# Gathers on GpSimd spaced by a written strip of zeros instead of by ties to the other engines

**Profile.** The page is one execution under the profiler, slowest core; times in us unless marked ns, Lnnn a source line. Parts: engine busy times, 40 slices in busy tenths (PEclk is TensorE's granted clock), DMA queues, the critical chain, the costliest instruction groups (busy, mean ns, idle before and its releaser), DMA issues. The chain is left out here.

```text
span 5749.8 us, 159851 instructions
## 1 busy us (share of the span) xinstructions
PE 5004.9 (87%) x49582; PEld 3401.6 (59%) x49582; DVE 4398.4 (76%) x13500; ACT 2285.9 (40%) x5686; POOL 3133.3 (54%) x3144
## 2 busy tenths in 40 slices
PE   3699888889998988738996999998899996899995
PEld 1355555555555555426775677774577774577773
DVE  7577777777777777788996888884688886788886
ACT  3433333333333333324443444445444444444442
POOL 2477777777777777560000656550555552555551
PEclk9666776776667666557776999999999998999997
DMA  3544444444444444343334434343433435543436
GB/s 127 158 118 115 119 120 118 120 119 117 116 114 120 118 118 116 95 134 104 92 92 119 125 118 118 116 112 108 137 117 117 117 117 133 157 117 117 117 117 163
DMA packets 541998, 688.37 MB, mean 120 GB/s; under 512 B 217072, under 2 KB 427905, under 8 KB 541722
## 3 DMA queue, kind: packets, MB, share of 16 engines
q0 software_dynamic: 140208, 338.71, 21.6%
q1 hardware_dynamic: 401692, 348.45, 20.6%
HBM read 619.25 MB, written 67.52 MB: 119 GB/s over the span
## 5 line engine op out<-in xcount | busy, mean ns | idle before, releaser
L744 POOL DMA_INDIRECT at_kv<-kv_tab,at_idx x1568 | 1602.8, 1022 | 536.9 <-issue 378.1
L2254 ACT ACTIVATE ag_msg<-ag_pair 128x768 bf16<-128x768 f32 x1200 | 940.2, 809 | 1306.5 <-PE ag_pair L2184 1305.5
L2193 PE MATMUL ag_sum<-ag_hot,ag_msg 128*128 128x240 bf16 x10800 | 1265.5, 267 | 1.3 <-DVE ag_msg L2123 1.3
L2193 PEld LDWEIGHTS ag_sum<-ag_hot,ag_msg 128*128 128x128 bf16 x10800 | 983.1, 98 | 332.2 <-issue 286.2
L2068 POOL DMA_INDIRECT ag_spill<-g_tab,ag_idx x600 | 582.0, 970 | 1086.3 <-DMA ag_idx<-spill_tab 578.5
L2075 POOL DMA_INDIRECT ag_spill<-g_tab,ag_idx x750 | 712.6, 950 | 348.4 <-PE ag_pair L2184 203.0
L2106 DVE TENSOR_SCALAR ag_hot<-iota_win,ag_node 128x240 bf16<-128x240 bf16 x4350 | 900.7, 294 | 0.0
L2184 PE MATMUL ag_pair<-xs,ag_pick 128*32 128x384 bf16 x14400 | 755.0, 330 | 62.7 <-DVE ag_pick L2096 62.4
L2123 DVE CAST ag_msg<-ag_pair 128x768 bf16<-128x768 f32 x600 | 571.9, 953 | 135.8 <-PE ag_pair L2184 125.9
L2184 PEld LDWEIGHTS ag_pair<-xs,ag_pick 128*32 128x32 bf16 x14400 | 302.3, 96 | 320.2 <-issue 149.4
L2096 DVE TENSOR_SCALAR ag_pick<-ag_pick,iota_p 128x1024 bf16<-128x1024 bf16 x450 | 217.4, 483 | 287.9 <-DMA ag_pick<-slot_tab 287.9
(11 more groups left out here) (330 smaller groups left out, 8126.3 us busy)
## 6 DMA issues: line engine op xcount, KB each, us to landing
ag_pick<-slot_tab SPq DMA_DIRECT2D x150, 768.0 KB
rk_hi_bc<-hi_tab SPq DMA_DIRECT2D x50, 896.0 KB
at_attr<-attr SPq DMA_DIRECT2D x196, 128.0 KB
at_qd<-q_tab SPq DMA_DIRECT2D x1568, 12.0 KB
at_kv<-kv_tab,at_idx POOLq DMA_INDIRECT x1568, 2.9
ag_spill<-g_tab,ag_idx POOLq DMA_INDIRECT x1350
tr_dv<-dinv_tab SPq DMA_DIRECT2D x72, 256.0 KB
g_tab<-xs SPq DMA_DIRECT2D x48, 384.0 KB
```

Source lines behind the costliest of these rows:

```text
L744: nc.gpsimd.indirect_dma_start(kv[:, s.slot, ch, :], None, env["kv_tab"], bass.IndirectOffsetOnAxis(ap=idx[:, s.slot, ch:ch + 1], axis=0)) ...
L2193: last = nc.tensor.matmul(sum_ps[k][:, 0:WIN], row[:, part * DIM:(part + 1) * DIM], hot[:, k, ch, :], start=first and part == 0, stop=end ...
L2254: nc.scalar.activation(msg[:, p % 4, :, :], pair_ps[p % 3][:, :, 0:3 * DIM], ACT.Copy).then_inc(copied[p], 1)
```

**Timings so far.**

| what | value |
|---|---|
| device time, median of 3 (lowest to highest) | 5768.05 us (5753.15 to 5779.09) |
| profiled execution, its own time | 5751.54 us |
| profiled execution, span of the trace | 5749.8 us |
| mean granted clock of TensorE, share of full speed | 0.813 |
| busy: TensorE matmul / VectorE / ScalarE / GpSimd | 5004.9 / 4398.4 / 2285.9 / 3133.3 us |
| gathers in attention (line 744) | 1568, mean 1022 ns |
| gathers in aggregation (lines 2068 and 2075) | 600, mean 970 ns, and 750, mean 950 ns |

**Task.**

```python
h = relu(layernorm(x))
q, k, v = h @ Wq.T, h @ Wk.T, h @ Wv.T          # 12500 x 8 heads x 16
scores = einsum('ehc,ehc->eh', q[dst], k[src]) / sqrt(16) + edge_attr @ We.T
ex     = exp(scores - segment_max(scores, dst)[dst])
alpha  = ex / segment_sum(ex, dst)[dst]
x = x + segment_sum(v[src] * alpha[:, :, None], dst)
...
h = relu(layernorm(x))
for W, b, g, beta in three_layers:               # 128->256->128->128
    h = segment_sum((h @ W)[src] * norm[:, None], dst) + b
    h = batch_norm(relu(h) or h, g, beta)        # no relu in the last layer
x = x + h
```

**Modification.** The waits on other engines that spaced the gathers are removed. Behind each gather GpSimd writes 448 zeros of float32 into each of eight partitions of a scratch tile that nothing reads; two such strips are used in turn. Gather number n waits for a count that says that strip n - 2 has been written. The waits that protect the slots are kept, and so is all other work.

```diff
+REST = 448
 ...
 (attend)
+        rest = tile("rest", [HEADS, 2, REST])
 ...
-                def pace(s, ch):
-                    if ch == 0:
-                        s.freed(pool, bc_read[0], 3)
-                    if ch == 1:
-                        s.freed(pool, md_made, 3)
-                    if ch == 2:
-                        s.freed(pool, prod_made, 2)
-                    if ch == 3:
-                        s.freed(pool, near_read, 3)
-                    if ch == 4:
-                        s.freed(pool, qk_made, 2)
-                    if ch == 5:
-                        s.freed(pool, m_kept, 3)
-                    if ch == 6 and not (isinstance(s.n, int) and s.n < 4):
-                        pool.wait_ge(added, 2 * (s.nth - 4))
-                    if ch == 7:
-                        s.freed(pool, msg_made, 3)
-
                 def gather(s):
                     pool.wait_ge(idx_in[s.slot], 16 * s.use)
                     s.freed(pool, msg_made, SLOTS)
                     for ch in range(C):
-                        pace(s, ch)
+                        if not (isinstance(s.n, int) and s.n * C + ch < 2):
+                            pool.wait_ge(rested, C * s.nth - (C + 1 - ch))
                         alone(pool)
                         nc.gpsimd.indirect_dma_start(
                             kv[:, s.slot, ch, :], None, env["kv_tab"],
                             bass.IndirectOffsetOnAxis(ap=idx[:, s.slot, ch:ch + 1], axis=0)
                         ).then_inc(kv_in[s.slot][ch], 16)
+                        nc.gpsimd.memset(rest[:, ch % 2, :], 0.0).then_inc(rested, 1)
 ...
 (aggregate)
+        rest = tile("rest", [HEADS, 2, REST])
 ...
                 for o in range(TAIL_C):
-                    s.freed(pool, picked[(1, 2, 3, 5)[o]], 1)
+                    if not (isinstance(s.n, int) and s.n * GATHER_C + o < 2):
+                        pool.wait_ge(rested, GATHER_C * s.nth - (GATHER_C + 1 - o))
                     alone(pool)
                     nc.gpsimd.indirect_dma_start(
                         spill[:, k, o, :], None, table,
                         bass.IndirectOffsetOnAxis(ap=idx[:, k, o:o + 1], axis=0)).then_inc(tail_in[k], 16)
+                    nc.gpsimd.memset(rest[:, (k + o) % 2, :], 0.0).then_inc(rested, 1)
                 s.freed(pool, summed, 2)
                 for o in range(TAIL_C, GATHER_C):
-                    s.freed(pool, picked[(6, 7, 8, 10, 11)[o - TAIL_C]], 1)
+                    if not (isinstance(s.n, int) and s.n * GATHER_C + o < 2):
+                        pool.wait_ge(rested, GATHER_C * s.nth - (GATHER_C + 1 - o))
                     alone(pool)
                     nc.gpsimd.indirect_dma_start(
                         spill[:, k, o, :], None, table,
                         bass.IndirectOffsetOnAxis(ap=idx[:, k, o:o + 1], axis=0)).then_inc(spill_in[k], 16)
+                    nc.gpsimd.memset(rest[:, (k + o) % 2, :], 0.0).then_inc(rested, 1)
```

More of the change, by code:

```diff
@@ L646, in attend @@
         hot_widened, place_cast = sem("hot_widened"), sem("place_cast")
+        rested = sem("rested")
         (hot_made, hot_turned, hot_copied, place_made, place_turned, place_copied, bias_made, q_spread, prod_made,
@@ L2000, in aggregate @@
         copied = [sem(f"copied{k}") for k in range(PAIRS)]
-        summed, added, tail_made, tail_summed = (sem(s) for s in ("summed", "added", "tail_made", "tail_summed"))
+        summed, added, tail_made, tail_summed, rested = (sem(s) for s in ("summed", "added", "tail_made", "tail_summed",
+                                                                          "rested"))
         (late_in, late_row_in, late_hot_made, late_to_made, late_summed, late_done, late_set, late_moved) = (
```

**Forecast.** GpSimd's pace of gathers was to bound attention: 1602.8 us of gathers, 753 us of strips and half of 470 us of gaps make 2591 us, 451 more; aggregation adds nothing. Forecast 6200 us, range 5930 to 6480.

**Outcome.** Change in run time: +7.8%.

| | before | after |
|---|---|---|
| device time, median of 8 runs (lowest to highest) | 5765.83 us (5753.15 to 5779.09) | 6215.41 us (6210.76 to 6218.19) |
| span of the profiled execution | 5749.8 us | 6213.9 us |
| attention: first to last gather | 219.8 to 2354.3: 2134.5 us | 220.7 to 2747.4: 2526.7 us |
| aggregation with its transforms: first to last gather | 3164.4 to 5640.8: 2476.4 us | 3551.8 to 6109.6: 2557.8 us |

The kernel became slower: the ratio is 1.0777, with a 95% interval of 1.0764 to 1.079. Attention lost 392 us and the three aggregations 81 us; the part between them lost nothing (810 us before, 804 after).

What follows compares the result with a forecast made beforehand.

Steps and rivals of the forecast that it cites:

- GpSimd is nearly full, though nobody waits for its gathers: Attention: gathers took 1602.8 us busy and 536.9 us idle; the multiply reading rows waits at most 0.3 us.
- the slack at 67 us: Attention: GpSimd's idle time less 470 us for 1568 gaps between gathers leaves about 67 us.
- The ties are worth almost nothing: Attention: removing the waits on other engines gains no more than the true slack, about 67 us.
- A strip costs about 0.48 us whatever its number of partitions: Attention: each 8x448 zero write takes about 0.48 us on GpSimd, in order; 753 us for 1568.
- Half of the gap of 0.30 us is hidden: Attention: half the issue gap between gathers disappears under the strip; GpSimd needs 2591 us, 451 more.
- the forecast's two extremes: Attention's gap wholly hidden under the strip, 216 us more and 5980 us, or wholly kept, 686 more and 6450 us.
- Forecast 2591 us on GpSimd: Attention: GpSimd's time for gathers, strips and half of the gaps, 451 us more than before.
- A span of aggregation lasts over 16 us, so nothing is added there: Aggregation: nine gathers with strips fit within a span of over 16 us, so 0 us is added.
- nine gathers with strips need about 15 us: Aggregation: GpSimd's series for one span takes about 15 us, strips included.
- Disturbance between the engines: Both stages: removed ties or strips' writes disturb VectorE and TensorE's clock; over 5850 us even without strips; no chance given.

**Why the prediction was right, and which term of it was not.**

**The main cause.** The kernel lost 450 us because the strips (the zero writes behind each gather) lengthen GpSimd's series of gathers until it is the longest work in a block of attention, and narrowly in a span of aggregation. In attention 1568 gathers, gaps and strips took 1538.8 + 276.8 + 723.2 = 2538.8 us where gathers and gaps took 2139.7 us, and GpSimd is seen waiting there for no other engine. With the strips taken out and the ties (the removed waits on other engines) left out as well the kernel took 5764.5 us, ratio to before 1.0007 (0.9987 to 1.0027). With all of attention's strips kept but half of its gathers left out, it took 5770.2 us: strips are harmless as long as GpSimd has time for them.

**"GpSimd is nearly full, though nobody waits for its gathers": right.** Before, the gathers filled 2139.7 us of a stage in which VectorE waited for gathered rows only 4 times, 15.2 us in all, and not once between 600 and 2400 us. The prediction put the slack at 67 us, against 753 us of strips; without ties and strips GpSimd stood waiting for a free slot for 154 us. After the change the multiply that reads the rows waited for them once in practically every block (139 waits between 600 and 2400 us).

**"The ties are worth almost nothing": right.** Without ties and without strips the kernel was as fast as before, within 0.3% either way.

**"A strip costs about 0.48 us whatever its number of partitions": right.** It took 461 ns in attention, 723 us in all. The estimate came from a write of 128x512 (529 ns) and from two writes of equal length on 8 and on 128 partitions (11,572 and 10,764 ns).

**"Half of the gap of 0.30 us is hidden": nearly right, by assumption.** Gathers straight behind one another keep 0.30 us between them, with ties and without; behind a strip the gap is 0.16 us, 0.18 on average, so two fifths were hidden. No row that the prediction shows settles this; the forecast's two extremes, 5980 and 6450 us, were the two ways in which it could have gone.

**The size of the loss in attention: 52 us too much in the sum.** Forecast 2591 us on GpSimd, measured 2538.8: the strips took 30 us less, the gaps 42 us more, and the gathers 64 us less, 1538.8 instead of 1602.8 us. They took 1538.1 us without strips too, so it comes with dropping the ties; the forecast had carried over the mean of before, 1022 ns. Before, 195 gathers started while VectorE's message multiply ran and took 1526 ns on average; after the change 176 did and took 1206 ns. The others took about 950 ns both times.

**"A span of aggregation lasts over 16 us, so nothing is added there": wrong.** This is the term that failed. Two spans of before, by the timeline of GpSimd at the second of the nine gathers of each, which waits for TensorE:

```profile
4303.82 1.07 POOL L2068 DMA_INDIRECT ag_spill<-g_tab,ag_idx  x1 [2.63 <-PE ag_pair L2184]
...
4318.31 0.95 POOL L2068 DMA_INDIRECT ag_spill<-g_tab,ag_idx  x1 [2.63 <-PE ag_pair L2184]
```

A span lasted 14.5 us in the steady part. The prediction shows no row for its figure of over 16 us; the whole stage, transforms and starts included, divided by the number of spans gives it (2476.4 / 150 = 16.5). After the change, at the fifth gather of two spans:

```profile
4513.73 0.95 POOL L2067 DMA_INDIRECT ag_spill<-g_tab,ag_idx  x1 [0.16 <-POOL ag_rest L2061]
...
4528.39 0.95 POOL L2067 DMA_INDIRECT ag_spill<-g_tab,ag_idx  x1 [0.16 <-POOL ag_rest L2061]
```

These two lie 14.66 us apart. Over all spans, GpSimd's gathers, strips and gaps come to 2245 us (the wait of 579.6 us for indices, at the three starts, left out), 15.0 us a span. Who waits for whom has turned round: before the change, from 3180 to 5640 us, GpSimd waited for TensorE; after it, from 3570 to 6110 us, TensorE waited 80 times for gathered rows, where it was twice before (total, times, longest us):

```profile
POOL ag_spill L2068 <- PE ag_pair L2184: 346.5, 137, 2.6
```

```profile
PE ag_sum L2217 <- DMA ag_spill<-g_tab,ag_idx: 53.9, 80, 4.1
```

Half a microsecond in each of 150 spans is about 75 us; measured were 81 us between first and last gather, and 69 us between the change in both stages (6215.4 us) and in attention alone (6146.1 us). With strips of half the length aggregation took 2477.6 us against 2476.4 before.

The forecast that nine gathers with strips need about 15 us came out, but with other terms: gathers of 0.98 us instead of 1.02, and longer strips. The 1350 strips of aggregation took 692.8 us, 512 to 514 ns each; at the 461 ns of attention they would have taken 622 us, and a span's series 14.5 us, no longer than the span of before (a sum that no run shows). So the loss of this stage is about as large as what the strips themselves lost there: the 121 that no VectorE instruction overlapped took 461 ns, the other 1229 took 518 on average.

So 6200 us against 6215 is partly luck: attention's loss was put 59 us too high (451 against 392) and aggregation's about 70 to 80 us too low. The sum also starts from about 5750 us where its two extremes start from about 5765; from there it would say 6215.

**Disturbance between the engines: not the cause in attention, open in aggregation.** TensorE's granted clock in attention fell from 0.68 to 0.59, but it was 0.68 with all strips and half the gathers. In aggregation VectorE's one-hot compares had taken 294 ns each before:

```profile
L2106 DVE TENSOR_SCALAR ag_hot<-iota_win,ag_node 128x240 bf16<-128x240 bf16 x4350 | 900.7, 294 | 0.0
```

After the change they took 343 ns, 100 us more of VectorE's time in all, and with strips of half the length they took 303 ns and the stage lost nothing; whether the 343 ns cost a part of the 69 to 81 us, beside the strips that grew longer themselves, was not separated.

**What to carry to other kernels.**

An engine for which nobody waits may still have no room: add its busy time and the gaps that it cannot avoid, and compare that with the period of the steady loop before giving it work. Read that period from two equal places in the timeline, not from the stage divided by its steps: here the one gives 14.5 us a span and the other 16.5. And a delay made of work on the issuing engine is paid for as far as it exceeds that engine's slack (here 723 us of strips, less 182 us of shorter gaps and 154 us of slack, make 387 of the 392 us that attention lost), whereas a wait on another engine's progress is not paid while the issuer is ahead. Work given to an idle moment can also take longer there than where it was measured: a strip took 461 ns in one stage and 513 in the other.

**What the runs showed of the hardware.**

A write between two gathers shortens the gap in front of the second one: 0.30 us from gather to gather, 0.16 us from strip to gather, for strips of 274 and of 461 ns alike. Of 0.46 us written, 0.32 us is therefore added. Behind two strips in a row, in the run with half the gathers, the gap was 0.36 us.

A gather that starts while VectorE's message multiply runs can be stretched. In the timeline after the change:

```profile
1517.32 1.22 DVE L808 TENSOR_TENSOR at_msg<-at_kv,at_msg 128x1024 f32<-128x1024 f32 x1
1517.44 1.92 POOL L730 DMA_INDIRECT at_kv<-kv_tab,at_idx  x1 [0.16 <-POOL at_rest L734]
```

It took 1.92 instead of 0.95 us, and the multiply kept its 1.22 us. In the whole trace 176 gathers started while a multiply ran, with a mean of 1206 ns; the 164 that were under way when one started took 956 ns, and the multiplies took 1217 ns either way. Strips that met the multiply took 461 ns like the others. The Trainium skill, page "GPSIMD Engine Reference", section "Specifications", says that GpSimd shares its SBUF interfaces with VectorE and contends with VectorE instructions that have two SBUF inputs; this multiply has two, and the trace agrees for such gathers, with 0.97 us lost by this one and nothing by VectorE.

In aggregation both sides lose: strips took 512 and 514 ns there instead of 461, while VectorE's one-hot compares rose from 294 ns, or 289 without strips and ties, to 343.
